# Moving waits inside a pair of tiles, and a side table one tile earlier, in a kernel of two adapter layers

### Which function is being tuned?

```python
x = x + einsum('bnr,bor->bno', einsum('bni,bri->bnr', x, B[ids]), A[ids])   # rank 16, own A and B for each batch row
base    = einsum('btd,od->bto', x, W)                                       # 1024 x 1024
logits  = einsum('btd,ed->bte', x, Wr) + 5.0 * one_hot(lang_ids)            # 8 experts
gates   = softmax over the two largest logits, 0 elsewhere
h       = einsum('btd,erd->bter', x, A1)                                    # 8 experts x rank 16
x = x + base + 2.0 * einsum('bter,bte,eor->bto', h, gates, B1)
```

### What does the change do?

Four moves, with no operation added or removed:

- In the pairs, ScalarE's second copy of x1 of tile a + 2 (`keep_raw(a + 2, 1)`) comes ahead of the copy of the fifth product (`copy_cd`), and VectorE's gated copies of tile b come ahead of `bx_rest(b + 2)`, with `bx_half_part(b + 2)` still ahead of them.
- GpSimd begins the t blocks at its step 3 in place of 4.
- In even single tiles the second of the two `bx` sums is finished only after the experts are weighed; TensorE's transpose of the gated values then waits for less.
- The first layer of tile 9 is added behind the last single tile in place of within it, and what depends on it (`split_b(9)`, `sums_of_pair(0)`) moves with it; `aT_part(9)` moves one tile earlier.

```diff
@@ -514,15 +514,17 @@
                 pool.wait_ge(a_lo_ready, m + 1)
                 reload_b(m + 2)
                 reload_a(m + 2)
-                if 4 <= m < 4 + CB:
-                    if m == 4:
+                if m < 3 + CB:
+                    if m == 3:
                         pool.wait_ge(w_lo_dve, len(LO_DVE))
                         pool.wait_ge(w_lo_act, len(LO_ACT))
-                    t_chunk(m - 4)
-                    pool.wait_ge(t_step, 10 * (m - 3))
-                if m >= 6:
-                    t_chunk_lo(m - 6)
-                    pool.wait_ge(t_lo, 2 * (m - 5))
+                    t_chunk(m - 3)
+                    pool.wait_ge(t_step, 10 * (m - 2))
+                if m == 3 + CB:
+                    t_chunk_lo(0)
+                if m >= 3 + CB:
+                    t_chunk_lo(m - 2 - CB)
+                    pool.wait_ge(t_lo, 2 * (m - 1 - CB))
 
             def s_lo(q, which, slot, raw):
                 pool.wait_ge(ss_hi, 4 * q + which)
@@ -821,15 +823,14 @@
                 make_part(n, 0, 0, K3).then_inc(h_psum, 1)
                 add_l0(n + 1)
                 make_part(n, 1, 0, K3)
-                turn_gated(n, bx_count(bx_made(n)))
+                turn_gated(n, bx_count(bx_made(n) - 1) + 1)
                 make_part(n, 2, 0, 12)
-                if n == K - 1:
-                    add_l0(K + 1)
                 pe.wait_ge(gt_ready, 2 * (n + 1))
                 add_lora(n, 0)
                 add_lora(n, 1)
                 make_part(n, 2, 12, K3)
                 add_lora(n, 2)
+            add_l0(K + 1)
 
             for q in range(PAIRS):
                 a, b = K + 2 * q, K + 2 * q + 1
@@ -1125,6 +1126,8 @@
                 exp_part(n)
                 if n + 1 < K:
                     x1_hi_part(n + 1)
+                if 3 <= n < 3 + CB:
+                    t_split(n - 3)
                 for m in turned(n)[1:] if n == 1 else turned(n):
                     xt_part(m)
                 if n == K - 2:
@@ -1136,17 +1139,12 @@
                 out_part(n, 1)
                 if n < K - 1:
                     a_hi_part(n + 2)
-                if n == K - 1:
-                    split_b(K + 1)
-                if 3 <= n < 3 + CB:
-                    t_split(n - 3)
                 out_part(n, 2)
 
             for q in range(PAIRS):
                 a, b = K + 2 * q, K + 2 * q + 1
                 more = b + 2 < T
-                if q > 0:
-                    split_b(b)
+                split_b(b)
                 s3_hi(q)
                 s2_hi(q)
                 if q == 0:
@@ -1177,9 +1175,9 @@
                     keep_raw(a + 2, 0)
                     swap_part(b + 2, b + 3)
                     raw_hi(a + 2, 1)
+                    keep_raw(a + 2, 1)
                 copy_cd(q)
                 if more:
-                    keep_raw(a + 2, 1)
                     pair_part(b + 2)
                     put_part(b + 2)
                 pair_out(b, 0, O[0], LB0, z_out)
@@ -1508,7 +1506,8 @@
             aT_part(2)
 
             for n in range(1, K):
-                for m in bx_tiles(n):
+                ahead = bx_tiles(n)[:1] if n % 2 == 0 else bx_tiles(n)
+                for m in ahead:
                     bx_half_part(m)
                     if n == 1:
                         xT_half(3, 0)
@@ -1516,10 +1515,12 @@
                 if n == 1:
                     a_lo_part(2)
                     xT_half(3, 1)
-                if n == K - 1:
-                    aT_part(K + 1)
+                for m in bx_tiles(n)[len(ahead):]:
+                    bx_half_part(m)
                 choose_experts(n)
                 weigh_experts(n)
+                for m in bx_tiles(n)[len(ahead):]:
+                    bx_rest(m)
                 if n + 1 < K:
                     x1_lo_part(n + 1)
                 else:
@@ -1534,21 +1535,22 @@
                     bT_part(m)
                 if n < K - 1:
                     aT_part(n + 2)
-                if n == K - 1:
-                    sums_of_pair(0)
+                if n == K - 2:
+                    aT_part(K + 1)
 
             for q in range(PAIRS):
                 a, b = K + 2 * q, K + 2 * q + 1
                 more = b + 2 < T
+                sums_of_pair(q)
                 if q == 0:
                     for c in range(CB):
                         t4_lo(c)
-                else:
-                    sums_of_pair(q)
-                if more:
+                if more and q > 0:
                     aT_part(a + 2)
                 choose_experts(a)
                 weigh_experts(a)
+                if q == 0:
+                    aT_part(a + 2)
                 if more:
                     turn_x_half(a + 2, 0)
                     bT_part(a + 2)
@@ -1568,8 +1570,9 @@
                 if more:
                     raw_lo(a + 2, 1)
                     bx_half_part(b + 2)
+                gated_t_part(b)
+                if more:
                     bx_rest(b + 2)
-                gated_t_part(b)
                 out_b1(q)
                 out_b2(q)
```

### What did one profiled run look like?

How to read it: one execution, slowest core, us unless ns; L and a number is a source line. 1 busy time by engine, 2 the same in 40 slices (tenths; PEclk the granted TensorE clock), 3 DMA queues, 4 the chain that set the end, 5 groups by cost and what they waited for, 6 DMA issues and landing times.

```text
span 548.9 us, 9809 instructions
## 1 busy us (share of the span) xinstructions
PE 516.4 (94%) x3356; PEld 462.6 (84%) x3356; DVE 383.7 (70%) x908; ACT 274.6 (50%) x617; POOL 278.8 (51%) x259
## 2 busy tenths in 40 slices
PE   7799999699989999999999999999998999999997
PEld 6688899599879878897987889898888989888896
DVE  5769666656857868586776858687685868777622
ACT  5446433333355645646464564555465554646521
POOL 5443328949975844455353545536354454535020
PEclk9699999999999999999999999999999999999999
DMA  8933523432242241524234151424316142430201
GB/s 311 325 95 100 144 77 95 125 92 87 73 125 87 83 169 39 168 70 128 97 102 149 39 189 60 133 81 111 141 53 193 43 135 78 114 136 1 79 27 51
DMA packets 31158, 60.45 MB, mean 110 GB/s; under 512 B 4348, under 2 KB 20476, under 8 KB 31108
## 3 DMA queue, kind: packets, MB, share of 16 engines
q1 hardware_dynamic: 24432, 38.81, 22.2%
q0 software_dynamic: 6656, 20.98, 12.7%
q10 hardware_dynamic: 20, 0.03, 0.0%
HBM read 43.02 MB, written 16.78 MB: 109 GB/s over the span
## 4 chain that ended last, share of the span: by engine, by line
PE 63%; DVE 14%; issue 7%; ACT 6%; POOL 6%; DMA 4%; ACTq 0%; DVEq 0%; POOLq 0%
PE o_bank L730 24%; PE o_bank L739 12%; PE x_bank L739 9%; PE o_bank L706 5%; PE x_bank L612 4%; DMA a_in<-in_L_cond_A_dram,a_run 4%; ACT bx_pair L936 3%; PE b_bank L588 2%; PE o_bank L693 2%; DVE xs L1191 2%; PE x_bank L706 2%; POOL a_t L429 2%; POOL t_raw L493 2%; PE o_bank L682 2%; DVE bx_all L1342 1%
## 5 line engine op out<-in xcount | busy, mean ns | idle before, releaser
L730 PE MATMUL o_bank<-w_hi,xs 128*128 128x512 f32 x384 | 125.9, 399 | 0.1
L529 POOL TENSOR_TENSOR xs<-xt,xs 128x512 fp32r<-128x512 f32 x36 | 47.1, 1308 | 118.2 <-ACT xs L996 69.2
L693 PE MATMUL o_bank<-w_hi,xs 128*128 128x324 f32 (+1 forms) x336 | 91.8, 347 | 0.0
L730 PEld LDWEIGHTS o_bank<-w_hi,xs 128*128 128x128 f32 x384 | 72.1, 188 | 18.0 <-issue 2.2
L540 POOL TENSOR_TENSOR a_t<-a_raw,a_t 64x1024 fp32r<-64x1024 f32 x22 | 52.9, 2403 | 45.0 <-DVE bx_t L1349 44.0
L730 PE MATMUL o_bank<-w_lo,xs 128*128 128x512 f32 x192 | 75.4, 392 | 0.0
L400 POOL DMA_INDIRECT a_in<-in_L_cond_A_dram,a_run x64 | 60.8, 950 | 19.4 <-issue 19.2
L1314 DVE STREAM_TRANSPOSE a_raw<-a_in 128x1024 f32<-128x1024 f32 x32 | 64.7, 2021 | 2.8 <-DMA a_in<-in_L_cond_A_dram,a_run 2.8
L693 PEld LDWEIGHTS o_bank<-w_hi,xs 128*128 128x128 f32 x336 | 60.7, 191 | 5.5 <-issue 1.0
L1234 DVE STREAM_TRANSPOSE xt<-x_near 128x512 f32<-128x512 f32 x48 | 57.9, 1209 | 0.5 <-issue 0.5
L693 PE MATMUL o_bank<-w_lo,xs 128*128 128x324 f32 (+1 forms) x168 | 57.3, 341 | 0.0
(11 more groups left out here) (155 smaller groups left out, 1103.9 us busy)
## 6 DMA issues: line engine op xcount, KB each, us to landing
out_dram<-out_sb SPq DMA_DIRECT2D x30, 512.0 KB, 3.1
x_near<-in_x_dram SPq DMA_DIRECT2D x104, 128.0 KB, 3.0
w_in<-in_L_cond_W_dram SPq DMA_DIRECT2D x6, 512.0 KB, 9.2
x_far<-in_x_dram SPq DMA_DIRECT2D x16, 128.0 KB, 8.4
x_near<-in_x_dram SPq DMA_DIRECT2D x2, 512.0 KB, 8.1
out_sb<-in_L_cond_W_dram SPq DMA_DIRECT2D x2, 512.0 KB, 15.0
a_in<-in_L_cond_A_dram,a_run POOLq DMA_INDIRECT x64, 3.5
out_dram<-out_sb SPq DMA_DIRECT2D x4, 162.0 KB, 2.6
```

The costliest lines, as they stand in the source:

```text
L529: nc.gpsimd.tensor_tensor(xs[:, slot, 1, :, :], raw, xs[:, slot, 0, :, :].bitcast(F32), ALU.subtract).then_inc(ss_lo, 1)
L693: mm = pe.matmul(O[part][:, 0:hi - lo], x1_at(n, c // CB, low)[:, c % CB, :], w[:, c, lo:hi], start=(k == 0), stop=(k == K3 - 1), skip_gro ...
L730: mm = pe.matmul(O[0][:, 0:hi - lo], xs[:, raw_slot(j, c // CB), low, c % CB, :], w[:, c, lo:hi], start=(k == 0), stop=(k == K3 - 1), skip ...
```

### How long did it take before?

| | us |
|---|---|
| median of 3 runs | 548.58 (547.61 to 553.17) |
| the profiled execution | 550.68 |
| its span in the profile | 548.9 |
| TensorE busy (matmul) | 516.4 (94%) |
| VectorE busy | 383.7 (70%) |
| ScalarE busy | 274.6 (50%) |
| GpSimd busy | 278.8 (51%) |

### Faster or slower?

The edit saved 3.4% of the run time.

The changed kernel took 531.29 us (median of 4 runs, 529.37 to 533.64), beside 550.33 us (547.61 to 553.17) for the kernel before: a ratio of 0.9655, with a 95% interval of 0.9578 to 0.9733. The span in the profile went from 548.9 to 531.8 us, 17.1 us less.

What follows compares the result with a forecast made beforehand. The prediction took TensorE to bound the kernel and subtracted 13.7 us for its waits in the pairs and 2.4 us net for the single tiles: 548.6 - 13.7 - 2.4 = 532.5 us, range 528.5 to 540.5.

Steps and rivals of the forecast that it cites:

- What bounds the pairs: Pairs: TensorE stops only at small VectorE waits, 11 times about 0.95 us and 11 times 0.3 us; new order readies both.
- That the delayed sums do no harm in the pairs: Pairs: the delayed bx sums still end over 1 us before the first layer of tile b + 2 is added.
- The price of those stops: Pairs: all of TensorE's waits for the low gated copy and the half sum are gained, 10.5 + 3.2 = 13.7 us.
- The single tiles: Single tiles: 6.4 us of waits for gated values go, 4 us of new waits come, net gain 2.4 us.
- Why those new stops arose: Single tiles: with a t block running, late sums and x1 split delay tile 4's gated copies about 3 us; tile 2 may lose 1.

### Why was the prediction right, and where its terms were off?

The forecast was 532.5 us, in a range of 528.5 to 540.5; measured were 531.29 us. **The main cause of the gain is the order of work inside the pairs.** With only the two moves there (the second copy of x1 ahead of the copy of the fifth product, the gated copies ahead of the last bx sums) the kernel took 533.65 us where the kernel before took 553.36 us on the same chip, and a round of a pair fell from 31.8 to 30.0 us, just as with the full change. The other moves had no net effect that these runs can show: spans of 531.3 us without and 531.8 us with them, and ratios to the kernel before of 0.967 and 0.966.

- **What bounds the pairs: right.** The prediction said that TensorE stops in each pair only at two small waits for VectorE, for a half sum of bx (x times B) and for the low part of the gated values, and that the new order has both ready in time. After the change these two stops are gone in all pairs from the second on. With the gated copies moved alone only the stop for the half sum stayed; with the copy of x1 moved alone only the one for the gated copy stayed, and one half-sum stop in pair 0.
- **That the delayed sums do no harm in the pairs: right.** It estimated over 1 us to spare before the first layer of tile b + 2; the trace shows 1.4 us (`bx_t` done at 258.2, needed at 259.6 us).
- **The price of those stops: too small.** The prediction took TensorE's idle time just ahead of the two stops, summed over 11 pairs: 10.5 + 3.2 = 13.7 us. From the second pair on that idle time was 9.5 + 2.9 = 12.4 us, and the rounds there gave 17.9 us. A stop costs more than TensorE's idle time. These are the two stops of a pair before (start us, us, operation, idle before), and then the place of the second one in the kernel after:

```profile
257.31 0.30 PE L573 MATMUL b_bank<-ident,gated 128*128 128x128 f32 x1 [0.29 <-DVE bx_half L1334]
...
259.16 0.31 PE L739 MATMUL x_bank<-w_hi,xs 128*128 128x324 f32 x1
260.41 0.44 PE L706 MATMUL o_bank<-lb_hi,gt_hi 128*128 128x376 f32 x1 [0.94 <-DVE gt_lo L1191]
```

```profile
257.61 0.31 PE L741 MATMUL x_bank<-w_hi,xs 128*128 128x324 f32 x1
257.76 0.33 PE L708 MATMUL o_bank<-lb_hi,gt_hi 128*128 128x376 f32 x1
```

  Around the stop for the gated copy the matmuls started 1.25 us apart before, where the same two start 0.15 us apart after; the idle row reads 0.94 us, and from the first matmul behind it to the next is another 0.1 us more (0.28 in place of 0.17 us). That makes 1.2 us, and with this stop alone removed a round fell by 1.24 us. At the half sum, the matmul ahead of the transpose and the one behind it started 0.73 us apart before (256.70 and 257.43 us) and 0.18 us apart after (255.71 and 255.89 us): 0.55 us, where the idle row reads 0.29. With the other stop gone already, removing this one took a round from 30.54 to 30.0 us. The two, 1.2 and 0.55 us, make up the 1.8 us of a round. What the idle rows miss hides in the busy time, which fell by 5.0 us over the pairs with the same matmuls: in an unbroken stream a matmul of about 0.31 us starts every 0.15 us, so the end of one lies under the next, and ahead of a stop it doesn't. The Trainium skill says that TensorE's end times in a trace are estimates and not observed (Perfetto Trace Analysis, section Tensor Engine Instruction); the distances between starts agree with the measured rounds here, 1.21 by starts and 1.24 us by rounds, and the idle row doesn't.
- **The single tiles: right in kind, too hopeful in size.** For tiles 1 to 7, ahead of the pairs, it counted 6.4 us of waits for gated values removed and 4 us of new waits, about 3 in tile 4 and 1 in tile 2. The old waits did go. The new ones for the gated copies were 3.09 us in tile 4, 2.67 us in tile 2, and 1.40 us in tile 6, which was not foreseen: 7.2 us, more than the 6.4 us that went. So these waits do not bear out the net gain of 2.4 us. The start of the pairs can't decide it: they began 0.6 us earlier than in the one profile before, but three more profiles with the old order in the single tiles began them 1.5 to 2.6 us later than that one. The mean granted clock differs there too: from 100 to 165.8 us it was 0.97 before and 1.00 after, and 0.95, 0.90 and 0.90 in the three others.
- **Why those new stops arose: right.** The sums of the second bx were put between the weighing of the experts and the gated copies, and run slowly while GpSimd makes a t block (the sums of weights for the pairs). Tile 4 after the change, from VectorE's timeline:

```profile
108.22 0.29 DVE L1391 TENSOR_TENSOR gated<-o_bank,gate 128x128 f32<-128x128 f32 x1
108.43 0.84 DVE L1340 TENSOR_TENSOR bx_all<-bx_half,bx_pair 128x128 f32<-128x128 f32 x1
109.31 0.93 DVE L1342 TENSOR_TENSOR bx_own<-bx_all,own 128x128 f32<-128x128 f32 x1
110.27 0.85 DVE L1344 CAST bx_hi<-bx_own 128x128 fp32r<-128x128 f32 x1
111.15 0.97 DVE L1347 SCALAR_TENSOR_TENSOR bx_t<-bx_hi,minus_odd,bx_own 128x128 fp32r<-128x128 f32 x1
112.05 1.27 DVE L1189 TENSOR_TENSOR xs<-x_bank,xs 128x512 fp32r<-128x512 f32 x2
113.25 0.27 DVE L1397 CAST gt_hi<-b_bank 128x128 fp32r<-128x128 f32 x1
```

  The four sums take 3.6 us here and 1.2 us in a pair, where the same rows read 0.29, 0.29, 0.23 and 0.41 us. With the t blocks begun one tile later again the stop in tile 2, where no t block then ran, was gone.
- **Pair 0: missed.** The prediction had no term for the first pair. The first layer of tile 9 now comes behind the last single tile, and the sums of pair 0 and its other first steps follow later or in another order. Pair 0 took 33.3 us with the full change and 30.8 us with the moves inside the pairs alone. TensorE's stops in it sum to 2.3 us in the first and 0.5 us in the second. This loss of 2.5 us is shown. With the t blocks begun one tile later again pair 0 still took 32.6 us, so most of the loss belongs to the other moves; which of them makes it was not separated.

That the sum came out within 1.2 us is in part luck. Terms missed in opposite ways: the pairs from the second on gave 4 us more than the 13.7 us counted for all, pair 0 gave 1.3 us back, and the start of the pairs moved by 0.6 us in place of 2.4. And the sum began at 548.6 us, the median of three runs, which is 550.33 us with the fourth: the gain forecast was 16.1 us, beside 19.0 us by the medians and 17.1 us by the two spans.

### What carries over to other kernels?

Where one engine runs an unbroken stream, price a stop by the distance between the starts around it, less the usual distance, and not by its idle time: in the pairs from the second on, 20 stops of TensorE with 12.4 us of idle time were worth 17.9 us here. When an operation is moved out of the way of one wait, look at which wait stands next behind it in the program: the late sums in the single tiles cleared the gated values and then held up the gated copies. A stage that comes once (the first pair) needs a term of its own beside the round that repeats.

### What did the runs show of the hardware?

Some of VectorE's steps stretched while GpSimd made a t block: in single tile 4 after the change, steps with two SBUF operands (`bx_all`, `bx_own`, `bx_t`) took 0.84 to 0.97 us in place of 0.29 to 0.41 us in a pair, and the cast from SBUF to SBUF (`bx_hi`) 0.85 in place of 0.23 us, while the gated product and `gt_hi`, which read PSUM, kept their 0.29 and 0.27 us. The Trainium skill says that a VectorE operation with two SBUF inputs contends with a GpSimd operation that reads SBUF, that a cast can contend as well, and that the ports the two engines share are an exclusive lock (SBUF — State Buffer, section Who interferes with whom). The trace agrees: the stretched steps take about as long as one of GpSimd's t steps, 0.86 to 0.92 us.
